# Last layer of a 256-row model: one multiplication moved to ScalarE, two reordered queues, and a second copy of the memory rows

### What is the reference?

```python
x = x + tanh(g_xattn[1]) * L1_xattn(layernorm(x), ctx_1024)
x = x + tanh(g_ffn[1])   * L1_ffn(layernorm(x))

def L1_xattn(hidden, memory):          # hidden: rows of x, memory: rows of ctx_1024
    normed = rmsnorm(hidden) * norm_w
    v_pool = concat([normed, memory])  # 256 own rows, 256 memory rows
    q = normed @ q_w.T
    k = v_pool @ k_w.T
    attn = softmax(mask(q @ k.T / 16))
    alpha = sigmoid(hidden @ gate_w.T + gate_b)
    return (1 - alpha) * hidden + alpha * (attn @ v_pool)

def L1_ffn(x):                         # 8 experts, the best one of each row
    top1 = argmax(x @ Wg.T)
    y = 0
    for e in range(8):
        h = gelu((xhat * ln_scale[e] + ln_bias[e]) @ W1[e] + b1[e])
        y += where(top1 == e, h @ W2[e] + b2[e], 0)
    return y
```

### What does the change do?

- `yv` is computed by ScalarE, in two activations (one for each chunk, with the ratio as scale) after `mem_turned`, in place of one GpSimd multiplication of 128x512 behind `z_power`.
- GpSimd computes `normed` (`values`) ahead of `in_power`, which was the other way round.
- VectorE computes the statistics of batch `f` (`in_stats`) ahead of `chosen`, which was the other way round.
- The memory rows are loaded twice: `mem_rows` for the turn, `mem` for the values. The load of `mem_rows` waits only for the turn of the batch before. TensorE turns them ahead of the down product, not behind it; the attention now waits for `mem`.

```diff
--- before.py
+++ after.py
@@ -1602,6 +1602,7 @@
         slot_now = sb("slot_here", [P, CH], I32)
         added = sb("added", [P, CH, C])
         mem = sb("mem", [P, CH, C])
+        mem_rows = sb("mem_rows", [P, CH, C])
         stats = [sb(f"cstats{n}", [P, CH, 6]) for n in range(2)]
         mv = [sb(f"cmv{n}", [P, CH, 2]) for n in range(2)]
         spread = [sb(f"cspread{n}", [P, 3, CH]) for n in range(2)]
@@ -1648,6 +1649,7 @@
         gathered = sem("gathered")
         gather_held = sem("gather_held")
         mem_in = sem("mem_in")
+        mem_rows_in = sem("mem_rows_in")
         (slot_set, x2_done, in_step, in_rstd, u_done, y_done, n_done, uT_ps, mT_ps, uT_done, uT_low, nT_done, mT_done, q_ps, q_done, g_ps, g_log, a_done) = [
             signal(n) for n in (
                 "slot_set x2_done in_step in_rstd u_done y_done n_done uT_ps mT_ps uT_done uT_low nT_done mT_done q_ps q_done g_ps g_log a_done").split()]
@@ -1700,7 +1702,9 @@
 
             def load_memory(s):
 
+
                 sp.wait_ge(mT_ps, free(s))
+                sp.dma_start(mem_rows[:, :, :], own_rows(d["ctx_1024"].rearrange(by_rows, p=P), s)).then_inc(mem_rows_in, 16)
                 sp.wait_ge(h_ps, free(s))
                 sp.dma_start(mem[:, :, :], own_rows(d["ctx_1024"].rearrange(by_rows, p=P), s)).then_inc(mem_in, 16)
 
@@ -1741,13 +1745,6 @@
                 nc.gpsimd.tensor_tensor(rstd[0][:, :, :].rearrange("p a c -> p (a c)"), spread[0][:, :, :].rearrange("p a c -> p (a c)"),
                                         g["power"][:, 0:3 * CH], ALU.pow).then_inc(in_rstd, 1)
 
-            def layer_norm(s):
-
-                pool.wait_ge(u_done, done(s))
-                pool.wait_ge(mix_step, free(s, 5))
-                nc.gpsimd.tensor_tensor(yv[:, :, :], u[:, :, :], ratio[:, :].unsqueeze(2).to_broadcast([P, CH, C]), ALU.mult) \
-                    .then_inc(y_done, 1)
-
             def values(s):
 
                 pool.wait_ge(u_done, done(s))
@@ -1779,12 +1776,12 @@
 
             def period(b, f, m, h, x):
 
+
                 work(x, z_low)
                 work(m, u_low)
+                work(m, values)
                 work(f, in_power)
-                work(m, values)
                 work(h, z_power)
-                work(m, layer_norm)
                 work(b, gather)
 
             pipeline(pool, period, product_low, None, up_low)
@@ -1825,6 +1822,14 @@
                 act.wait_ge(l_ps, free(s, CH))
                 nc.scalar.copy(poolT[:, :, 0:T], halved(ps_in[:, 0, :])).then_inc(mT_done, 1)
 
+            def layer_norm(s):
+
+                act.wait_ge(u_done, done(s))
+                act.wait_ge(mix_step, free(s, 5))
+                for ch in range(CH):
+                    last = nc.scalar.activation(yv[:, ch, :], u[:, ch, :], ACT.Copy, scale=ratio[:, ch:ch + 1])
+                last.then_inc(y_done, 1)
+
             def gate_tanh(s):
 
                 act.wait_ge(g_log, done(s))
@@ -1863,6 +1868,7 @@
                 work(x, gelu)
                 work(m, q_turned)
                 work(m, mem_turned)
+                work(m, layer_norm)
                 work(m, gate_tanh)
 
             pipeline(act, period, None, None, up_high)
@@ -2033,8 +2039,8 @@
                 work(x, choice_turned)
                 work(h, probs_turned)
                 work(m, keys_normed)
+                work(f, in_stats)
                 work(x, chosen)
-                work(f, in_stats)
                 work(h, mix)
                 work(h, z_stats)
                 work(m, gate_logits)
@@ -2116,9 +2122,9 @@
                 last.then_inc(g_ps, 1)
 
             def turn_mem(s):
-                pe.wait_ge(mem_in, 16 * s + 16)
+                pe.wait_ge(mem_rows_in, 16 * s + 16)
                 pe.wait_ge(q_done, done(s))
-                transposes(ps_in[:, 0, :], lambda ch: mem[:, ch, :]).then_inc(mT_ps, 1)
+                transposes(ps_in[:, 0, :], lambda ch: mem_rows[:, ch, :]).then_inc(mT_ps, 1)
 
             def logits(s, ch):
                 if ch == 0:
@@ -2142,6 +2148,7 @@
                 pe.wait_ge(pT_act, done(s))
                 pe.wait_ge(pT_dve, done(s))
                 pe.wait_ge(n_done, done(s))
+                pe.wait_ge(mem_in, 16 * s + 16)
                 for ch in range(CH):
                     for k in range(CH + 1 + ch):
                         last = nc.tensor.matmul(ps_mem[:, 0, ch * C:(ch + 1) * C], attnT[:, ch, k, :],
@@ -2209,8 +2216,8 @@
                 work(x, choices)
                 work(h, attention)
                 work(m, gate)
+                work(m, turn_mem)
                 work(x, down)
-                work(m, turn_mem)
 
             pipeline(pe, period, None, None, up_bias, experts_ready)
```

### What did one profiled run look like?

The page is one execution under the profiler, slowest core; times in us unless marked ns, Lnnn a source line. Parts: engine busy times, 40 slices in busy tenths (PEclk is TensorE's granted clock), DMA queues, the critical chain, the costliest instruction groups (busy, mean ns, idle before and its releaser), DMA issues. The chain is left out here.

```text
span 801.5 us, 15051 instructions
## 1 busy us (share of the span) xinstructions
PE 670.4 (84%) x5000; PEld 521.6 (65%) x5001; DVE 500.0 (62%) x1145; ACT 316.4 (39%) x544; POOL 251.3 (31%) x275
## 2 busy tenths in 40 slices
PE   1459999999999988832979999998849899999986
PEld 1246767666675756521868888887737677777764
DVE  3567798898889757253555444446435777777551
ACT  2225856557484762430122222221113444344330
POOL 2222415334142431052462000045235344442210
PEclk9868999999999998655998999999968999999996
DMA  8393101010500000002980000085010011110000
GB/s 194 99 354 111 28 1 40 0 39 13 183 1 14 15 1 14 2 13 63 346 296 20 26 26 26 26 289 176 14 40 23 25 40 39 39 40 27 27 14 13
DMA packets 50823, 55.27 MB, mean 69 GB/s; under 512 B 19264, under 2 KB 46816, under 8 KB 48992
## 3 DMA queue, kind: packets, MB, share of 16 engines
q1 hardware_dynamic: 41184, 30.86, 12.9%
q0 software_dynamic: 7200, 23.07, 8.3%
q10 hardware_dynamic: 2400, 0.84, 0.4%
HBM read 39.30 MB, written 15.47 MB: 68 GB/s over the span
## 5 line engine op out<-in xcount | busy, mean ns | idle before, releaser
L1479 DVE TENSOR_TENSOR act_rows<-act_rows,eps 128x512 f32<-128x512 f32 x38 | 26.1, 687 | 76.3 <-PE eps L1531 56.0
L1529 PE MATMUL eps<-high_w,ehT_high 128*128 x152 | 61.0, 401 | 8.5 <-issue 5.3
L852 DVE TENSOR_REDUCE qs<-ps_att 128x4 fp32r<-128x1024 f32 (+1 forms) x48 | 57.1, 1220 | 15.0 <-PE ps_att L1107 15.0
L1530 PE MATMUL eps<-low_w,ehT_high 128*128 x152 | 60.5, 398 | 0.0
L1531 PE MATMUL eps<-high_w,ehT_low 128*128 x152 | 60.4, 397 | 0.0
L1346 POOL TENSOR_TENSOR low_w<-raw_w,high_w 128x1024 fp32r<-128x1024 f32 x18 | 43.2, 2426 | 34.6 <-DMA raw_w<-in_L_ffn_expert_wv 21.3
L450 POOL TENSOR_TENSOR qk<-rope_a,rope_b 128x512 f32<-128x512 f32 x16 | 23.0, 1439 | 88.1 <-DVE rope_b L842 88.1
L604 ACT ACTIVATE probs<-ps_att 128x1024 f32<-128x1024 f32 x48 | 47.8, 1027 | 7.1 <-PE ps_att L1129 7.0
L1449 ACT ACTIVATE act_rows<-eps 128x512 f32<-128x512 f32 x38 | 22.8, 599 | 69.2 <-PE eps L1531 69.1
L1449 ACT ACT_TABLE_LOAD x8 | 10.3, 1283 | 91.9 <-PE eps L1531 91.9
L858 DVE RECIPROCAL y_rec<-ps_att 128x256 f32<-128x256 f32 x16 | 28.1, 1757 | 28.9 <-PE ps_att L1155 28.5
(11 more groups left out here) (318 smaller groups left out, 1911.9 us busy)
## 6 DMA issues: line engine op xcount, KB each, us to landing
slots<-zeros SPq DMA_DIRECT2D x1, 8576.0 KB, 28.0
high_w<-in_L_ffn_expert_wv POOLq DMA_DIRECT2D x6, 1024.0 KB, 10.1
raw_w<-in_L_ffn_expert_wv POOLq DMA_DIRECT2D x6, 1024.0 KB, 14.5
high_w<-in_L_ffn_expert_proj POOLq DMA_DIRECT2D x3, 1024.0 KB, 6.4
raw_w<-in_L_ffn_expert_proj POOLq DMA_DIRECT2D x3, 1024.0 KB, 8.6
rows<-slots SPq DMA_DIRECT2D x19, 128.0 KB, 2.0
slots<-out_rows SPq DMA_DIRECT2D x19, 128.0 KB, 1.7
ctx_in<-in_ctx SPq DMA_DIRECT2D x8, 256.0 KB, 2.9
```

Of the source, the lines that this page charges most:

```text
L852: nc.vector.tensor_reduce(minus, ps_att[half][:, :, :].rearrange("p b (i k) -> p b i k", k=w), AX.X, ALU.max, negate=True).then_inc(s_max[ ...
L1529: nc.tensor.matmul(to, hT_high[lane][:, cc, :], high_w[:, these], start=cc == 0, stop=False)
L1530: nc.tensor.matmul(to, hT_high[lane][:, cc, :], low_w[:, these], start=False, stop=False)
```

### How fast was the old version?

| | before |
|---|---|
| median of three runs | 801.08 us |
| the profiled execution's own time | 804.06 us |
| span of that execution in the trace | 801.5 us |
| TensorE (PE) busy | 670.4 us, 84% |
| VectorE (DVE) busy | 500.0 us, 62% |
| ScalarE (ACT) busy | 316.4 us, 39% |
| GpSimd (POOL) busy | 251.3 us, 31% |
| granted TensorE clock, mean of the span | 0.918 |
| granted clock, 606 us to 780 us | 1.00 |
| granted clock, 780 us to 801.5 us | 0.66 |

### What was expected?

It took TensorE to bound the kernel, with one wait of about 0.7 us a period. Six borders (4.2 us), z in the filling (0.7) and first periods (0.3) gave 5.2 us: 796 us, 8 in 10 for 792 to 799.8.

### Faster or slower?

Faster: a run takes 1.2% less time than it did.

| | before | after |
|---|---|---|
| median | 801.08 us (3 runs; 803.0 with a fourth beside the change) | 791.56 us (4 runs, 789.21 to 795.56) |
| ratio to before | 1 | 0.988, 95% interval 0.9843 to 0.9917 |
| the profiled execution's own time | 804.06 us | 789.34 us |
| its span | 801.5 us | 787.5 us |
| first logits to last period border | 149.01 us | 141.92 us |

The changed kernel is 1.2% faster (0.8 to 1.6%), 6.6 to 12.6 us. Timed a second time it had the ratio 0.9902 (0.9867 to 0.9938), from four executions; a fifth took 1565.23 us, about twice as long, and is left out, its cause unknown.

A forecast was written before the change was run, and what follows sets the result against it.

The forecast's parts named there:

- TensorE sets the pace, with one wait of 0.7 us for ScalarE's copy: Full periods: TensorE busy 21.28 of 22.05 us; nearly all the rest is the logits' wait for the copied memory rows.
- The early turn is worth 0.7 us at each of six borders, the other parts act beside TensorE: Period borders from 647 to 757 us: turning memory rows ahead of the down product hides ScalarE's copy, 4.2 us in all.
- Its size: Gain of turning the memory rows early: about 0.7 us at each period border.
- z shrinks from 1.44 towards 0.75 us: z, without GpSimd's simultaneous yv (1.03 us), should shorten, so gathers and z's low part start earlier.
- The statistics fit into VectorE's wait for the gelu: VectorE's statistics, moved ahead of the choice's product, fit into its 1.74 us wait.
- The filling gives 0.7 us through z and 0.3 us more, beside one of the six borders: Pipeline filling: of TensorE's 1.55 us wait for z, 0.7 us returns; the first periods give about 0.3 us more.
- The drain of the pipeline, behind the last border, stays: From 760 us on, no batch is in the changed steps, so no gain was expected there.
- The way to lose: normed beside VectorE's mixing delays z about 1.6 us for TensorE; a period grows about 0.95 us, time 807 us.
- VectorE waits for GpSimd: Mixing: its 1.64 us step beside normed was read as VectorE waiting; both GpSimd operations in its chain would be 2.8 us.

### Why was the prediction right in direction and wrong on how the gain comes about?

The cause of the gain is shown: a full period of the last layer fell from 22.05 to 20.90 us because TensorE's path and the chain of VectorE and GpSimd beside it, which were nearly equally long, became shorter together. TensorE's path was shortened by the early turn (the memory rows turned ahead of the down product, which hides ScalarE's copy of them), the chain by moving yv to ScalarE or by the two new queue orders. With the early turn alone the period stayed at 22.09 us (ratio 0.999), with everything but the early turn it was 21.8 to 22.0 us (0.9965), with the early turn and yv on ScalarE it was 21.0 us, with the early turn and the two new orders 20.9 us.

- *TensorE sets the pace, with one wait of 0.7 us for ScalarE's copy.* Half right. It was busy 21.28 of 22.05 us, and the early turn does remove that wait. But a second path was as long: from the end of the attention over the mixing, the power, yv and two gathers to the low part of z, 12.65 us, ending at 718.76 us, when TensorE by its own path would have begun the up product at 718.62.
- *The early turn is worth 0.7 us at each of six borders, the other parts act beside TensorE.* This step failed. The early turn alone won 0.9 us at the logits and lost it again: TensorE came to the turn of z 0.41 us later behind the logits' start than before, and stood for 0.73 us at z's low part, where it had stood for 0.28. The prediction took the wait that was in the list of waits for the whole distance to the next limit.
- *Its size.* 1.15 us in the period shown and 1.09 us in the mean of five, against the 0.7 us predicted. 0.68 to 0.77 us is the wait. Another 0.22 us is the end of the last transpose: the turn and the wait behind it held TensorE for 1.33 us (734.43 to 735.76 us) before, and the turn alone holds it for 0.43 us after, since the next matmuls start while it drains. The Trainium skill, "TensorE: Matmul & The Clock Gate", in "Step-by-step: what each phase is for", says the same: a matmul's drain overlaps the next one's filling. The trace agrees: the next matmul starts 0.43 us after the group's start, and ScalarE's copy, which needs the finished group, only after 0.63 us (722.23 less 721.60 us). The last 0.28 us are the wait for the low part of z, which the prediction looked for only in the filling of the pipeline.
- *z shrinks from 1.44 towards 0.75 us.* Right: 0.73 us.
- *The statistics fit into VectorE's wait for the gelu.* Right: its wait before the choice's product fell from 1.74 to 0.34 us, and the mixing starts within 0.1 us of the attention's end, not 0.53 us behind it.
- *The filling gives 0.7 us through z and 0.3 us more, beside one of the six borders.* Right in size: the two first periods took 15.42 and 23.64 us before, 14.66 and 22.76 after, 1.6 us less. With the early turn alone they took 14.82 and 23.28 us, so about 1.0 us of it is the turn's; with yv on ScalarE beside it they took 14.65 and 22.75 us, 0.7 us less. The prediction left out what the new order costs ahead of them, told below.
- *The drain of the pipeline, behind the last border, stays.* Its instructions did. Its time moved with the granted clock: 43.95 us before, 39.6 and 41.97 us in two traces of the changed kernel, and 39.8 to 42.2 us in the others.
- *The way to lose: GpSimd's own values (`normed`) beside VectorE hold it up.* Right as a mechanism, but not where it was feared. In the full periods the own values now overlap the first two mixing steps; the second is 0.92 instead of 0.69 us, while the third falls from 1.64 to 0.69 us, and GpSimd's power pays with 1.82 instead of 1.36 us, which nobody waits for. From the start of the mixing to that of z's power are 5.07 us, not 5.78. Ahead of the first logits, which the prediction left out, it did cost: VectorE's low part of `u` took 2.11 us beside the own values, not 0.69, and the queries started 1.4 us later. The four traces with the new orders have 18.31 to 19.77 us from the first product copy to the first logits, the four without them 17.66 to 17.99 us; the clock differs between them as well.
- *VectorE waits for GpSimd.* The Trainium skill, "SBUF — State Buffer", in "Summary: rules for kernel authors", says of a VectorE operation with two inputs in SBUF (the on-chip memory) beside a GpSimd one that reads SBUF: "the second one to issue fully blocks until the first finishes". By that rule the third mixing step should wait for the own values to end: before, they ran to 709.36 us and the step (708.28 to 709.92) ended 0.56 us behind them, which fits a step of 0.69 us held back until about 709.2 us. In the changed kernel the second step ended 0.54 us behind them (701.35 and 700.81 us), and the low part of `u` 0.56 us (599.39 and 598.83 us), though its start is drawn ahead of theirs. Beside GpSimd's power the trace does not agree: the third step (701.38 to 702.07 us) ran in its usual 0.69 us while the power ran (700.75 to 702.57 us). Here the measurement decides.

The terms of the prediction gave 5.2 us; the traces show 7.1 us between the first logits and the last period border, and the timed ratios 9.6 us (6.6 to 12.6) and 7.8 us (5.0 to 10.7). The term that was too small is that of the full periods, 1.09 us in the mean and not 0.7. The time of 791.56 us lies 0.4 us below the range of 792 to 799.8 us, and "faster by over 1%" had been given only 0.16; the ratios of 1.2% and 0.98% stand on either side of that bound. That the forecast came so near is in part luck: the early turn, on which it put 4.2 of its 5.2 us, gained nothing measurable by itself.

What stays open: two of the kernels were timed faster than their traces account for. With yv on ScalarE alone it is 1.8 to 7.5 us, against 1.1 us in its trace; with the early turn and yv it is 8.7 to 18.6 us, against 6.7 us. With everything but the early turn, where yv is on ScalarE too, the two agree (0.6 to 5.0 us and 1.1 us). Only one execution of each is traced, and the stages ahead differ between traces by several us, so no cause is shown.

### What carries over to other kernels?

A wait in the list is worth its length only until the next path: before counting on it, follow each other engine's chain from the last common event (here the end of the attention) to its next meeting with the limiting engine, and compare the two lengths. Look for hand-overs without a bracket: an operation that starts 0.1 us after another engine's finishes may be bound by it, even where the drawn end of the previous group fills the gap. Where two chains are level, test parts in pairs; here the decisive part gave nothing alone. And follow a new queue order through the filling too: what starts beside an idle engine in a full period can start beside a busy one there.

### What did the runs show of the hardware?

The end of the program depends on TensorE's granted clock, and that fell once or twice there, over the same instructions. Windows from 775 us of the kernel before, and from 765.4 us of the changed one, at the same places of the program:
```profile
775.00:780.04 5.04, 2.45 (x15) 1.68 (x14) 1.86 (x7) 1.07 (x2) 1.96 (x2) 1.00 0.16 54
780.04:784.00 3.96, 3.82 (x20) 3.85 (x21) 0.69 (x4) 0.00 (x0) 0.00 (x0) 0.57 0.00 0
784.00:788.00 4.00, 1.78 (x14) 1.16 (x13) 1.96 (x3) 1.57 (x4) 0.00 (x0) 0.86 0.00 0
788.00:792.00 4.00, 4.00 (x9) 2.81 (x10) 0.00 (x0) 0.00 (x0) 0.00 (x0) 0.50 0.00 0
```
```profile
765.40:770.42 5.02, 2.52 (x15) 1.77 (x14) 1.77 (x7) 1.07 (x2) 1.96 (x2) 0.95 0.16 54
770.42:774.40 3.98, 3.84 (x22) 3.88 (x23) 0.76 (x5) 0.00 (x0) 0.00 (x0) 0.63 0.00 0
774.40:778.40 4.00, 1.78 (x13) 1.13 (x12) 1.96 (x3) 1.57 (x4) 0.00 (x0) 1.00 0.02 4
778.40:783.00 4.60, 4.60 (x20) 3.02 (x18) 0.00 (x0) 0.00 (x0) 0.00 (x0) 1.00 0.00 0
```
In both, TensorE was busy for half of the first 5 us, and its clock fell in the up product behind them (0.57 and 0.63). In both it then had work for 1.78 of 4 us, waiting for the gelu and the choice. Of these two, only the kernel before had its clock fall to half (1.2 GHz) again, and the first eight down matmuls took 3.78 us where the changed kernel's took 1.99 at full clock (2.4 GHz). The whole down product took 9.6 us (787.79 to 797.43 us) and 5.2 us (777.94 to 783.10 us): the 4.4 us behind the last border. The changed kernel's second trace had its clock at 0.57 in the first part of the down product (785.0 to 788.5 us), and the part behind its last border took 41.97 us. So some 4 us of the difference between two single traces of this program can be the clock's.

A table load of ScalarE can become a wait when a step moves in front of it: with yv on ScalarE and the late turn, it stood ahead of the copy of the turned z in the first periods (1.28 us, ending at 670.15 us) and behind it in the last two, and these are the periods of 22.0 and of 21.8 us. In the kernel before it stands at the same places and costs nothing: there it ended 0.40 us ahead of the turned z (671.35 and 671.75 us).
